# Audio tower on 8 cores: three products of ones, Wo in two halves, new orders on all engines

### Which function is being tuned?

```python
def tower(x, ...):
    x = x[:, :n_patch * 16, :].reshape(bsz, n_patch, 1024)
    h = layer_norm(layer_norm(x, g1, b1) @ W + b, g2, b2)
    n = layernorm(h)
    Q, K, V = rope(n @ Wq + bq), rope(n @ Wk + bk), n @ Wv + bv
    s = where(causal_window_mask, einsum('bghtd,bgsd->bghts', Q, K) * SCALE, neg)
    h = h + einsum('bghts,bgsd->bghtd', softmax(s), V) @ Wo + bo
    n = layernorm(h)
    soft = sigmoid(pweight) - sigmoid(nweight)
    weight = einsum('oin,n->oi', soft, exps * sigmoid(mask_weight)) * scale
    bias = bit_ste(einsum('on,n->o', pbias - nbias, bexps)) * biasscale
    return h + n @ weight.T + bias
```

### What does the change do?

`WARM_UPS` goes from 1 to 3: three products of ones ahead of the first turn. Wo is loaded in eight transfers of 128 KB, the four groups' first halves and then the four second halves, with one semaphore for each half; `wo_high(i)` waits for its own half. The lists of calls of SyncE, TensorE, ScalarE, GpSimd and VectorE are reordered; the calls themselves are the same.

```diff
@@ -38,7 +38,7 @@
 FOLD_ROWS = FOLD_AT + EXTRA + 1
 FOLD_END = 3 * Q + FOLD_ROWS
 POOL_W = (1, 3, 5)
-WARM_UPS = 1
+WARM_UPS = 3
 
 CHUNK = 4
 CHUNKS = OWN // CHUNK
@@ -184,7 +184,7 @@
         wqkv_here = [sem(f"wqkv_here{i}") for i in range(WQKV_PIECES)]
         unit_here = [sem(f"unit_here{u}") for u in range(UNITS)]
         b_here = [sem(f"b_here{i}") for i in range(3)]
-        wo_here = [sem(f"wo_here{g}") for g in range(GROUPS)]
+        wo_here = [sem(f"wo_here{i}") for i in range(2)]
         (columns_here, gates_here, rows_here, bo_here, qkv_bias_here, tables_here, out_stored) = map(sem, (
             "columns_here", "gates_here", "rows_here", "bo_here", "qkv_bias_here", "tables_here", "out_stored"))
         x_turned, x_scaled, x_hi_s, x_lo_s = map(sem, ("x_turned", "x_scaled", "x_hi_s", "x_lo_s"))
@@ -306,8 +306,10 @@
 
             def load_wo():
                 sp.wait_ge(wqkv_lo_s, WQKV_PIECES)
-                for g in range(GROUPS):
-                    sp.dma_start(wo_raw[quadrant(g)], Wo[g * P:(g + 1) * P].rearrange("(e d) n -> d e n", d=HEAD)).then_inc(wo_here[g], 16)
+                for i in range(2):
+                    for g in range(GROUPS):
+                        rows = Wo[g * P + i * P // 2:g * P + (i + 1) * P // 2].rearrange("(e d) n -> d e n", d=HEAD)
+                        sp.dma_start(half_of(wo_raw, i)[quadrant(g)], rows).then_inc(wo_here[i], 16)
 
             def slot_values(c):
 
@@ -331,28 +333,28 @@
             load_w(0)
             load_w(1)
             load_b()
+            load_tables()
             load_rows(1)
             load_w(2)
-            load_tables()
+            load_w(3)
             load_rows(2)
-            load_w(3)
             load_w(4)
+            load_wqkv(0)
             load_gates()
-            load_wqkv(0)
             load_wqkv(1)
+            load_unit(0)
             load_wqkv(2)
-            load_unit(0)
             load_unit(1)
             load_unit(2)
             load_wo()
             load_unit(3)
             load_unit(4)
+            load_unit(5)
             load_output_bias()
             slot_values(0)
             slot_values(1)
-            load_unit(5)
+            slot_values(2)
             load_unit(6)
-            slot_values(2)
             slot_values(3)
             load_unit(7)
             store(0)
@@ -605,53 +607,53 @@
             warm_up()
             x_turn(0, 0)
             x_turn(0, 1)
-            turn_qkv_bias()
             spread_row(0)
             spread_row(1)
-            x_product(0, 0)
             x_turn(1, 0)
             x_turn(1, 1)
+            x_product(0, 0)
             x_product(0, 1)
-            fold_turn(0)
             x_product(0, 2)
+            x_product(0, 3)
             x_turn(2, 0)
             x_turn(2, 1)
-            x_product(0, 3)
+            fold_turn(0)
             x_product(1, 0)
+            x_product(0, 4)
             x_product(1, 1)
-            x_product(0, 4)
             x_product(0, 5)
             x_product(0, 6)
             x_product(0, 7)
+            turn_qkv_bias()
             x_product(1, 2)
             x_product(1, 3)
-            x_product(2, 0)
+            turn_angles()
             y_fold(0)
             x_product(1, 4)
             x_product(1, 5)
-            turn_angles()
             fold_turn(1)
+            x_product(2, 0)
             x_product(1, 6)
             x_product(1, 7)
-            turn_f_bias()
             y_fold(1)
             x_product(2, 1)
             x_product(2, 2)
+            turn_f_bias()
             x_product(2, 3)
             x_product(2, 4)
             x_product(2, 5)
+            h_turn(0)
             x_product(2, 6)
+            x_product(2, 7)
             fold_turn(2)
-            h_turn(0)
-            x_product(2, 7)
+            project(0, 0)
             y_fold(2)
-            project(0, 0)
             project(0, 1)
             h_turn(1)
             unit_product(0)
+            k_turn(0)
             unit_product(1)
             project(1, 0)
-            k_turn(0)
             q_turn(0)
             project(1, 1)
             h_turn(2)
@@ -665,8 +667,8 @@
             unit_product(2)
             q_turn(2)
             unit_product(3)
+            scores(2)
             values(0)
-            scores(2)
             scores(3)
             values(1)
             unit_product(4)
@@ -676,8 +678,8 @@
             unit_product(6)
             values(3)
             wo_tile(1)
+            f_turn(0)
             wo_tile(2)
-            f_turn(0)
             unit_product(7)
             f_turn(1)
             f_tile(0)
@@ -808,8 +810,7 @@
                 nc.scalar.activation(prob[:, c % 2, :, 0:SEQ], prob[:, c % 2, :, 0:SEQ], ACT.Exp, scale=SCALE).then_inc(p_exp, 1)
 
             def wo_high(i):
-                for g in range(GROUPS):
-                    act.wait_ge(wo_here[g], 16)
+                act.wait_ge(wo_here[i], 16 * GROUPS)
                 act.wait_ge(y_acc, NT)
                 nc.scalar.activation(half_of(wo_hi, i), half_of(wo_raw, i), ACT.Copy).then_inc(wo_hi_s, 1)
 
@@ -837,68 +838,68 @@
                 nc.scalar.activation(gate, gate, ACT.Tanh, scale=0.5).then_inc(gate_tanh, 1)
 
             load_columns()
+            load_row_vectors()
+            extra_high()
             load_qkv_bias()
-            load_row_vectors()
-            bias_high()
-            extra_high()
-            w_high(0)
             x_high(0, 0)
             x_high(0, 1)
+            w_high(0)
+            w_high(1)
             b_high()
-            w_high(1)
-            rows_evacuate()
             w_high(2)
             w_high(3)
+            w_high(4)
             x_high(1, 0)
             x_high(1, 1)
-            w_high(4)
+            rows_evacuate()
+            bias_high()
             w_high(5)
+            coef_high(0)
+            mask_high()
+            ident_high()
             w_high(6)
-            coef_high(0)
             w_high(7)
+            wqkv_high(0)
             x_high(2, 0)
             x_high(2, 1)
-            ident_high()
-            wqkv_high(0)
             sums_high()
+            angles_evacuate()
+            gate_tanhs()
             coef_high(1)
             f_bias_high()
-            angles_evacuate()
             wqkv_high(1)
-            gate_tanhs()
             wqkv_high(2)
             h_normalise(0)
-            coef_high(2)
             h_high(0)
             unit_tanhs(0, 0)
+            coef_high(2)
             unit_tanhs(0, 1)
             unit_tanhs(1, 0)
             unit_tanhs(1, 1)
             h_normalise(1)
+            h_high(1)
+            values_out(0)
+            wo_high(0)
+            wo_high(1)
             unit_tanhs(2, 0)
-            values_out(0)
-            h_high(1)
-            wo_high(0)
+            queries_out(0)
             wf_high(0)
             h_normalise(2)
-            queries_out(0)
-            mask_high()
             values_out(1)
             h_high(2)
             unit_tanhs(2, 1)
             unit_tanhs(3, 0)
-            wo_high(1)
             unit_tanhs(3, 1)
+            unit_tanhs(4, 0)
+            queries_out(1)
             exponentials(0)
-            queries_out(1)
             values_out(2)
-            unit_tanhs(4, 0)
             unit_tanhs(4, 1)
+            unit_tanhs(5, 0)
             exponentials(1)
             queries_out(2)
+            wf_high(1)
             o_high(0)
-            wf_high(1)
-            unit_tanhs(5, 0)
             unit_tanhs(5, 1)
             o_high(1)
             exponentials(2)
@@ -909,9 +910,9 @@
             o_high(2)
             o_high(3)
             unit_tanhs(7, 0)
-            unit_tanhs(7, 1)
             f_normalise(0)
             f_high(0)
+            unit_tanhs(7, 1)
             f_normalise(1)
             wf_high(3)
             f_high(1)
@@ -1023,14 +1024,12 @@
 
             constants()
             clear_b()
-            clear_slots()
-            clear_pads()
             fold_roots(0)
+            clear_gates()
             w_low(1)
             w_low(3)
             w_low(5)
             fold_roots(1)
-            clear_gates()
             ffn_bias()
             inverse_root("y", 0)
             gates_of_bits()
@@ -1039,20 +1038,22 @@
             inverse_root("y", 1)
             inverse_root("h", 1)
             inverse_root("y", 2)
+            clear_pads()
             rope_add(0, 0)
             rope_add(0, 1)
+            clear_slots()
             inverse_root("h", 2)
             rope_add(1, 0)
             rope_add(1, 1)
             rope_add(2, 0)
+            rope_add(2, 1)
             divide(0)
-            rope_add(2, 1)
             divide(1)
-            divide(2)
-            divide(3)
             add_output_bias(0)
             add_output_bias(1)
             add_output_bias(2)
+            divide(2)
+            divide(3)
             inverse_root("f", 0)
             inverse_root("f", 1)
             inverse_root("f", 2)
```

(82 more changed lines are left out.)

### What did one profiled run look like?

One profiled execution on the slowest core, in us unless ns is written; L12 is line 12 of the kernel. 1 busy time (PEld: TensorE's weight loads), 2 busy tenths in 40 slices (PEclk: granted clock), 3 DMA queues, 4 the chain that ended last, 5 costly groups with the idle time before them and its releaser, 6 DMA issues.

```text
span 91.4 us, 2033 instructions; the slowest of 8 cores (88.5 to 91.4 us)
## 1 busy us (share of the span) xinstructions
PE 81.1 (89%) x708; PEld 60.1 (66%) x708; DVE 68.9 (75%) x163; ACT 49.7 (54%) x80; POOL 30.0 (33%) x60
## 2 busy tenths in 40 slices
PE   5317999998999997999996899999998999899980
PEld 2016548875667864995994699557573787578970
DVE  0016999899899999998895998788988755946330
ACT  0503846898508238965059993959693833832000
POOL 6700253250873542043350304502079702100000
PEclk9999999999999999999999999999999999999999
DMA  2799899970989739259999915859239000002041
GB/s 25 193 228 212 241 325 318 278 243 12 278 262 366 247 50 320 89 104 247 229 308 274 316 56 162 309 98 329 71 110 371 4 0 0 0 0 79 29 172 57
DMA packets 13718, 16.03 MB, mean 175 GB/s; under 512 B 1079, under 2 KB 11431, under 8 KB 13708
## 3 DMA queue, kind: packets, MB, share of 16 engines
q1 hardware_dynamic: 13416, 15.87, 59.2%
q10 hardware_dynamic: 292, 0.03, 0.3%
HBM read 14.96 MB, written 0.75 MB: 172 GB/s over the span
## 4 chain that ended last, share of the span: by engine, by line
PE 53%; DVE 21%; ACT 9%; DMA 8%; issue 4%; POOL 1%; ACTq 0%; DVEq 0%; POOLq 0%
DMA qkv_bias<-in_qkv_bias 8%; PE s_bank L368 5%; PE s_bank L370 5%; PE s_bank L369 5%; PE wide L370 5%; PE wide L369 5%; PE wide L368 5%; DVE stats L1070 4%; PE unit_bank L595 4%; DVE wqkv_lo L1128 4%; PE wide L388 4%; PE s_bank L525 3%; ACT norm L704 2%; DVE h L1206 2%; PE wide L541 2%
## 5 line engine op out<-in xcount | busy, mean ns | idle before, releaser
L368 PE MATMUL s_bank<-weights,acts 128*128 128x512 f32 (+1 forms) x24 | 11.0, 458 | 0.2 <-DVE weights L1128 0.2
L370 PE MATMUL s_bank<-weights,acts 128*128 128x512 f32 (+1 forms) x24 | 9.7, 404 | 0.0
L369 PE MATMUL s_bank<-weights,acts 128*128 128x512 f32 (+1 forms) x24 | 9.7, 403 | 0.0
L368 PE MATMUL wide<-weights,acts 128*128 128x512 f32 (+2 forms) x24 | 8.6, 360 | 0.0
L370 PE MATMUL wide<-weights,acts 128*128 128x512 f32 (+2 forms) x24 | 8.6, 357 | 0.0
L369 PE MATMUL wide<-weights,acts 128*128 128x512 f32 (+2 forms) x24 | 8.5, 356 | 0.0
L949 POOL TENSOR_TENSOR q_stage<-row_stage,with_sin 128x256 f32<-128x256 f32 (+1 forms) x6 | 4.4, 736 | 11.4 <-DVE with_sin L1254 11.4
L369 PE MATMUL wide<-wqkv_lo,hT_hi 128*128 128x384 f32 (+1 forms) x24 | 8.1, 337 | 0.0
L370 PE MATMUL wide<-wqkv_hi,hT_lo 128*128 128x384 f32 (+1 forms) x24 | 8.1, 337 | 0.0
L368 PE MATMUL wide<-wqkv_hi,hT_hi 128*128 128x384 f32 (+1 forms) x24 | 8.1, 336 | 0.0
L1070 DVE BATCH_NORM_STATS2 stats<-row_stage 128x6 f32<-128x512 f32 (+1 forms) x6 | 3.8, 678 | 4.2 <-DMA row_stage<-in_x_rows 4.2
(11 more groups left out here) (180 smaller groups left out, 217.3 us busy)
## 6 DMA issues: line engine op xcount, KB each, us to landing
unit_stage<-in_ffn_units SPq DMA_DIRECT2D x2, 1024.0 KB, 9.4
q_stage<-in_ffn_units SPq DMA_DIRECT2D x2, 1024.0 KB, 8.2
row_stage<-in_ffn_units SPq DMA_DIRECT2D x2, 1024.0 KB, 5.9
w_stage<-in_ffn_units SPq DMA_DIRECT2D x2, 1024.0 KB, 7.7
w_stage<-in_W SPq DMA_DIRECT2D x3, 512.0 KB, 11.4
w_stage<-in_Wqkv SPq DMA_DIRECT2D x3, 512.0 KB, 5.2
row_stage<-in_x_rows SPq DMA_DIRECT2D x2, 512.0 KB, 8.3
w_stage<-in_Wo SPq DMA_DIRECT2D x4, 256.0 KB, 5.9
```

Source lines behind the costliest of these rows:

```text
L368: nc.tensor.matmul(bank, lh, rh, start=first, stop=False)
L369: nc.tensor.matmul(bank, lh, rl, start=False, stop=False)
L370: return nc.tensor.matmul(bank, ll, rh, start=False, stop=last)
```

### What were the times without the change?

| what | before |
|---|---|
| median of 3 runs | 93.87 us |
| profiled execution | 93.32 us |
| its span, slowest core | 91.4 us |
| spans of the 8 cores | 88.5 to 91.4 us |
| TensorE matmul busy | 81.1 us (89%) |
| TensorE weight load busy | 60.1 us (66%) |
| VectorE busy | 68.9 us (75%) |
| ScalarE busy | 49.7 us (54%) |
| GpSimd busy | 30.0 us (33%) |
| chain that ended last | PE 53%, DVE 21%, ACT 9%, DMA 8%, issue 4% |
| moved by DMA | 16.03 MB |

### What was predicted before the run?

TensorE (busy 81.1 of 91.4 us) and VectorE were taken to limit the kernel together over most of the span. 93.87 - (0.8 + 0.6) = 92.5 us, with other moved waits 92.3 us; range 90.8 to 94.3.

### What happened to the run time?

Run time went up by 2.5%.

The changed kernel takes 97.01 us (median of 4 runs, 96.01 to 98.10) against 94.80 us before (median of 4, 93.49 to 97.53). The ratio is 1.0254 with a 95% interval of 1.0161 to 1.0346: slower by about 2.5%, where 1.7% faster was forecast.

What follows compares the result with a forecast made beforehand.

Steps and rivals of the forecast that it cites:

- Other waits moved by the new orders may give a little more: Whole kernel: waits shifted by the reordered call lists were to take the forecast from 92.5 to 92.3 us.
- The head gains 0.8 us: Start, up to W's eighth piece at 21.9 us: VectorE no longer waits 0.76 us for the bias; 0.8 us counted, not 3.
- The middle gains 0.6 us by Wo in halves: Around h's third turn: Wo's first half lands earlier, cutting waits of 4.39 and 0.86 us; 0.6 us counted.
- The strongest way to the other side: Eight Wo transfers land later, ScalarE waits 2 us longer, TensorE starves near 50 us: 95.9 us; slower given 0.13.
- The tail's products are the same: End of the kernel: its products are unchanged, so nothing was subtracted from the gain there.

### Why was the prediction wrong?

The main cause of the loss is the order of SyncE's queue. In the new order the load of bit unit 6 stands behind the third chunk's small copies of V, which attention reads, and unit 5 ahead of all copies. SyncE issues 14 copies in 13.58 us, so unit 6 goes out at 62.94 us instead of 59.42 us, although its slot is free at 58.6 us. On the slowest core ScalarE waits 3.0 us for it and TensorE 1.8 us, and six matmuls after it run at the lower clock level for another 1.2 us. On all eight cores ScalarE waits for this load, 0.8 to 3.0 us, and before the change on none. This order alone, in the kernel before, takes 1.0232 of its time (1.0079 to 1.0386). With unit 6 alone put back ahead of the third chunk's copies in the changed kernel, the wait falls to 0.28 us and the ratio is 1.0152 (1.0058 to 1.0247) where it was 1.0254 (1.0161 to 1.0346).

The prediction, step by step:

- "Other waits moved by the new orders may give a little more." This is the step that failed. The prediction costed the visible waits that the change removes and gave the rest of the reordering a small gain, 0.2 us, without following a single moved call. The waits that it moved cost 3 us on the slowest core, 1.8 us of TensorE's standing and 1.2 us of lower clock. It could be read from the diff and the trace: unit 6 went out at 59.42 us in the kernel before, right when its slot came free, and 9 of the copies took 7.91 us of SyncE.
- The head gains 0.8 us, as VectorE no longer waits for the bias. The mechanism at the start was right: the spread took 1.90 us instead of 3.62 us, and the turns of four blocks 0.57 us instead of 0.98 us. But the 0.8 us didn't arrive. VectorE's last pieces of W start at 20.61 us instead of 20.57 us: the wait for the bias is gone, while two of VectorE's subtractions took 1.65 and 1.39 us beside GpSimd's. TensorE's wait there was for the seventh piece and not the eighth, and only 0.23 us long; the product behind it starts at 21.55 us instead of 21.51 us. And some of the clock was given back: three products of ones alone, in the kernel before, took 1.0122 of its time (1.0041 to 1.0203), with a rest of 1.81 us and then turns of 1.05 us instead of 0.60 us on the slowest core. The term of 0.8 us measured zero or less.
- The middle gains 0.6 us by Wo in halves. ScalarE's wait for Wo fell from 4.39 us to 1.12 us and TensorE's wait of 0.86 us for the queries vanished. Yet the third turn of h, with the same calls of TensorE ahead of it, starts at 47.1 to 49.4 us over the cores, and started at 46.8 to 49.6 us before. So the two waits went as the prediction says, and no gain in time shows at that point, from the head or from the middle.
- The strongest way to the other side was named as Wo in eight transfers, landing later, at 95.9 us. The side came, by another way: Wo landed earlier. What starved the engines was another load in the same queue, which landed at 69.4 us, some 25 us after Wo.
- The tail's products are the same. They are, and the last product took as long as before, 9.8 us. The matmuls at the lower clock lie ahead of it, in the product with Wo.

The rest of the loss has more than one candidate. The two parts don't add up: 2.3% for the queue and 1.2% for the products of ones, measured alone in the old kernel, are more than 2.5%. In the changed kernel with unit 6 put back, 1.5% stays. It mostly goes away when four more products that nothing reads fill TensorE's rest in the head (ratio 1.0012, 0.9955 to 1.0069) or when two of the three products of ones are taken out (1.0062, 0.9996 to 1.0129). That supports the clock of the head, which dips on three of eight cores when unit 6 alone is put back and on none in either of these two; the intervals overlap, so it isn't shown. The other candidate is the queue again: with unit 6 put back, the slowest core still waits 0.8 us for the copies of V and 1.1 us for the tile that ScalarE normalises behind the tanh of unit 7, against nothing and 0.4 us before, and no run tests it. Open stays also why, with unit 6 late, one product of ones took 1.0416 (1.0324 to 1.0508) where three took 1.0254 (1.0161 to 1.0346).

### What carries over to other kernels?

When a queue's order changes, take each load that moved back, and compare its issue time with the moment at which its buffer comes free: if the two were equal before, anything put ahead of it is a delay, and a run of many small copies can be a long one (here 13.58 us for 14). Orders of different engines are fitted to each other, so one of them alone taken back can be worse than either whole: with the second half of SyncE's order put back in the changed kernel the ratio was 1.0518, where both new gave 1.0254. Raising TensorE's clock early pays only if the work behind it can follow; with three products of ones as the only change it arrived early, rested, was slow again on four of eight cores, and the kernel took 1.0122 of the time before.

### What did the runs show of the hardware?

- The time that SyncE takes to issue a DMA varies much. In the changed kernel copies of V, most of 11.5 KB, took 0.56 to 0.78 us each from 57 to 63 us, with the DMA engines 11% busy, and 2.23 and 2.88 us between 52 and 57 us, at 83%. Full DMA engines alone don't explain it: a 1024 KB load was issued in 0.39 us at 42.80 us and another in 1.61 us at 44.05 us, and the share was 0.87 and 0.94 in the 2 us around each. The output bias took 3.51 us. The Trainium skill, DMA: Bandwidth & Descriptors, section "Issuing engines are not separate DMA queues", calls the time to initiate a DMA usually small relative to the DMA itself. No row here has a copy's own transfer time to compare, but the 13.58 us of 14 issues decide when the next load goes out.
- The same page, section "Anatomy of one DMA — SWDGE (gpsimd) path", says that any semaphore wait happens on the issuing sequencer and not in the DMA engines. The kernel before agrees, with SyncE as the issuer: its issue of unit 5 ends at 54.93 us, the next is unit 6 at 59.42 us, when its slot comes free, and the copies of the third chunk of V follow behind it at 59.90 us.
- TensorE's clock dips on some cores only. In the changed kernel core 1 was busy for 2.00 of the 4 us from 8 to 12 us and was granted 0.64 in the next 4 us. Core 7 was busy for 2.50 us of that stretch and 1.81 us of the next, and core 4 for 1.90 and 2.20 us, and both kept 1.00. With three products of ones as the only change, four cores of eight dipped, and the slowest was granted 0.63 from 16 to 20 us. The Trainium skill, TensorE: Matmul & The Clock Gate, section "What's actually happening", says that the default state is throttled and activity releases it; the fall after the rests agrees. The time is that of the slowest of eight cores, so a dip costs the kernel only where it makes a core the slowest: in the changed kernel's profile cores 1, 2, 3 and 6 dipped in the head, and the slowest was core 4.
- The granted clock in the profile was listed as 1.00 in the first 15 us of the kernel before, although a turn of four blocks of 112 columns took 0.98 us there and one of 128 columns 0.60 us later. The durations tell the level there, not the column.
